# Whole tiles and two-part tiles mixed in the expert stages of a two-layer network

## The chip, the cores and the metric

The kernel runs on one core of a Trainium2 chip. Its engines work side by side and meet at semaphores: TensorE (matmuls into the banks of PSUM, which are `ps0` to `ps7` here), VectorE, ScalarE, GpSimd, and SyncE, which sends most transfers. What counts is the time of one execution on the device in microseconds (us); of several executions the median is given.

## The reference, cut to what matters

Two layers follow each other on 2048 tokens of 256 values, all in float32. Each layer first applies a linear map that depends on the token's batch (low-rank in layer 0, a weighted sum of masked matrices in layer 1), then normalises, then adds a dense block and a routed one, in which each token goes to the two of 6 (layer 0) or 14 (layer 1) experts that its logits favour.

```
logits = xn @ gate_w + gate_b                        # layer 0; layer 1: softmax(xf @ router_w)
tw, ti = top_k(logits, 2)
h  = gelu(xn @ ew1[e] + eb1[e])                      # layer 0, 256 -> 512
eo = h @ ew2[e] + eb2[e]                             # 512 -> 256
...
routed = silu((xn * rms_w[e]) @ w1[e]) @ w2[e]       # layer 1, 256 -> 512 -> 256
w_bot  = sum over g of y[b, g] * weight[g] * mask    # layer 1's linear map
```

In layer 0 the routed sum is turned by four matrix exponentials and mixed with the dense block through a gate; in layer 1 two shared experts are the dense block.

## The kernel before

A *routed stage* (`routed`, once on every engine) doesn't compute every expert for every token. `route` and `queues` on VectorE rank the tokens, count how many picks each expert has, and give each of the 4096 picks a row in a queue in DRAM, where an expert's rows stand together, filled up to a whole number of parts. `scatter` on GpSimd writes the normalised rows there (32 indirect transfers), the stage works through the queue in tiles of 128 rows, and `gather` brings each token's two answers back. Which expert a part belongs to is only known on the chip: VectorE writes it into `table`, and every engine reads the entry it needs into a register (`value_load`) and addresses the weights, all of which lie in `units`, by it.

In layer 0 a part is a whole tile of 128 rows; 37 tiles are enough for any routing. In layer 1 a part is 64 rows, and a tile holds two parts, possibly of two experts; 39 tiles are enough. A tile of two parts uses TensorE's columns in two halves: the first product is computed for each part in matmuls of 64 columns (L1800 to L1808), and the second product for rows 0 to 63 (L1829) and rows 64 to 127 (L1831) with two weights.

The stage is a pipeline over steps k: in step k TensorE computes the first product of tile k-2, turns the rows of tile k (in layer 1 those of two tiles in every other step) and computes the second product of tile k-3. VectorE in the same step copies the first weights of tile k-1 (L1359, in layer 1 L1366 with a factor), adds the bias of the hidden values of tile k-2 (layer 0, L1383) and brings the output of tile k-3 out of PSUM (L1394, L1396); ScalarE applies Gelu or Silu (L911, L916) and, in layer 1, copies the weights of the second part (L903, L918 to L921). SyncE loads the rows (L586) and stores the answers (L622). From step 9 of layer 0 on VectorE also sums the masked weights of layer 1's map, two operations a step (`masked_weights`, L1337 and L1340). GpSimd has multiplied these weights by the mask before, in two operations (L731); their loads are sent in steps 2 to 6.

Each engine's program is its order of work; nothing reorders it. Ahead of layer 0's routed stage TensorE runs a dense block (L1856 and L1872) and the exponentials, while VectorE runs `route` and `queues` and then, in `exponentials`, takes the dense outputs of the first 8 tiles out of PSUM (L1442) between the steps of the polynomials; TensorE's second product of tile j of that block waits until output j-2 has been taken (L1866). Ahead of layer 1's stage TensorE runs the shared experts on the first 9 tiles (L1652, L1668, L1888, L1901) while routing and scatter run.

At the start SyncE sends the constants of the first map as one load (L535), and TensorE runs six matmuls on zeros (two instructions each, L1519) until they are there.

## Time and profile before

| | |
|---|---|
| median of 3 runs | 652.49 us (651.45 to 653.22) |
| the profiled execution | 652.93 us, its span 651.0 us |
| busy, share of the span | TensorE 98%, VectorE 55%, ScalarE 40%, GpSimd 27% |
| mean granted clock of TensorE | 0.997 |
| routed stage of layer 0, first to last matmul | 133.3 to 275.6 us |
| routed stage of layer 1, first to last matmul | 439.3 to 598.1 us |

The profile is one execution. A time is counted from the span's start, the first instruction to the last; the execution's own time is 1.9 us longer. A row's "idle before" is the time in which its engine had nothing running, with what ended it.

### The profile page before, as it was taken

How to read it: one execution, taken by the hardware profiler on the slowest of the kernel's cores; microseconds unless marked ns; L12 is line 12 of the kernel's file. 1: busy time of each engine (PE TensorE's matmuls, PEld its weight loads, DVE VectorE, ACT ScalarE, POOL GpSimd, SP SyncE). 2: the span in 40 equal slices, each digit the busy share in tenths (PEclk: the TensorE clock that was granted, in tenths of full speed). 3: DMA queues.
4: the chain of work that ended last, by engine and by line, in shares of the span. 5: the costliest groups of instructions: out<-in, count | busy, mean ns of one | idle time of the engine just before them, and what ended most of it. 6: DMA issues, size and time to landing. Idle time of an engine off the chain costs nothing. (4 is left out here: it accounts for less than half of the span.)

```text
span 651.0 us, 16849 instructions
## 1 busy us (share of the span) xinstructions
PE 635.6 (98%) x5689; PEld 505.2 (78%) x5690; DVE 356.0 (55%) x927; ACT 258.0 (40%) x532; POOL 178.8 (27%) x237
## 2 busy tenths in 40 slices
PE   9999999998999999999999999998999999999997
PEld 7766678798999999857678747597788888887756
DVE  6655896746777877716567754004344444442054
ACT  2566312212222222131336642216777777774120
POOL 3541577022000000067513407740000000000773
PEclk9999999999999999999999999998999999999999
DMA  8999452494222222189230055522222222221353
GB/s 311 393 396 306 148 161 106 146 143 93 73 72 66 72 73 65 49 311 394 79 129 2 2 195 162 225 82 59 67 64 64 64 64 64 64 64 42 105 164 119
DMA packets 55016, 85.65 MB, mean 132 GB/s; under 512 B 9280, under 2 KB 47040, under 8 KB 51648
## 3 DMA queue, kind: packets, MB, share of 16 engines
q1 hardware_dynamic: 48832, 68.36, 32.7%
q0 software_dynamic: 6144, 16.79, 7.8%
q8 instruction: 21, 0.34, 0.2%
q14 instruction: 19, 0.16, 0.1%
HBM read 54.71 MB, written 30.41 MB: 131 GB/s over the span
## 5 line engine op out<-in xcount | busy, mean ns | idle before, releaser
L1807 PEld LDWEIGHTS ps<-z_all,ring 128*64 128x64 f32 (+1 forms) x3088 | 149.9, 150 | 11.1 <-issue 8.6
L1807 PE MATMUL ps<-z_all,ring 128*64 128x64 f32 (+1 forms) x3088 | 154.3, 235 | 1.8 <-issue 1.8
L745 POOL DMA_INDIRECT z_all<-answer,pos_i x32 | 32.4, 1011 | 298.5 <-DMA answer<-z_all 289.3
L721 POOL DMA_INDIRECT queue<-z_all,pos_i x64 | 64.7, 1011 | 51.9 <-issue 18.9
L1829 PE MATMUL ps<-units,z_all 128*64 x312 | 73.9, 380 | 0.0
L1826 PE MATMUL ps<-units,z_all 128*128 x296 | 70.2, 380 | 0.2 <-issue 0.2
L911 ACT ACTIVATE z_all<-z_all 128x512 f32<-128x512 f32 x37 | 23.3, 630 | 110.5 <-DVE z_all L1383 110.5
L1826 PEld LDWEIGHTS ps<-units,z_all 128*128 128x128 f32 x296 | 53.3, 190 | 6.7 <-issue 0.9
L1831 PE MATMUL ps<-z_all 128*64 128x256 f32 x236 | 57.5, 380 | 0.0
L1396 DVE COPY z_all<-ps 128x256 f32<-128x256 f32 x39 | 16.5, 424 | 68.3 <-PE ps L1831 68.3
L903 ACT ACTIVATE ring<-units,col 128x512 f32 x78 | 51.9, 716 | 4.0 <-PE ps L1901 4.0
L1829 PEld LDWEIGHTS ps<-units,z_all 128*64 128x64 f32 x312 | 39.7, 137 | 14.9 <-issue 0.4
L1513 PE MATMUL ps<-con,z_all 128*128 128x128 f32 x248 | 44.5, 279 | 2.8 <-DMA z_all<-queue 1.9
L1366 DVE TENSOR_SCALAR ring<-units,col 128x512 f32 x78 | 34.4, 483 | 19.6 <-issue 19.6
L1513 PEld LDWEIGHTS ps<-con,z_all 128*128 128x128 f32 x248 | 29.7, 141 | 18.2 <-issue 12.4
L1888 PE MATMUL ps<-znt,units 128*128 128x512 f32 (+2 forms) x128 | 42.2, 488 | 0.5 <-DVE res L1421 0.5
L1872 PE MATMUL ps<-units,ring 128*128 128x256 f32 x192 | 42.3, 379 | 0.0
L1901 PE MATMUL ps<-units,ring 128*128 128x256 f32 x192 | 42.1, 379 | 0.0
L1856 PE MATMUL ps<-znt,units 128*128 128x512 f32 x96 | 41.7, 592 | 0.0
L916 ACT ACTIVATE z_all<-ps 128x512 f32<-128x512 f32 x39 | 23.3, 597 | 46.1 <-PE ps L1807 46.1
L1872 PEld LDWEIGHTS ps<-units,ring 128*128 128x128 f32 x192 | 36.3, 190 | 6.1 <-issue 1.4
L1901 PEld LDWEIGHTS ps<-units,ring 128*128 128x128 f32 x192 | 36.4, 190 | 6.0 <-issue 1.0
(198 smaller groups left out, 1003.4 us busy)
## 6 DMA issues: line engine op xcount, KB each, us to landing
units<-in_units SPq DMA_DIRECT2D x24, 1024.0 KB, 10.3
z_all<-queue SPq DMA_DIRECT2D x76, 128.0 KB, 2.1
answer<-z_all SPq DMA_DIRECT2D x76, 128.0 KB, 1.7
queue<-units SPq DMA_DIRECT2D x1, 4992.0 KB, 18.4
queue<-ring SPq DMA_DIRECT2D x1, 4736.0 KB, 27.8
units<-in_x_cols SPq DMA_DIRECT2D x4, 512.0 KB, 11.5
res<-in_x_rows SPq DMA_DIRECT2D x4, 512.0 KB, 13.7
units<-in_w1c SPq DMA_DIRECT2D x16, 128.0 KB, 4.2
```

The costliest lines, as they stand in the source:

```text
L721: nc.gpsimd.indirect_dma_start(queue[l], bass.IndirectOffsetOnAxis(pos_i[:, k, t:t + 1].bitcast(U32), 0), z_all[:, t, :], None).then_inc(y ...
L903: i = nc.scalar.activation(q_w1[:, s, 1, k * HID:(k + 1) * HID], flat[:, bass.ds(at + k * HID, HID)], ACT.Copy, scale=rms_flat[:, bass.ds( ...
L1366: i = V.tensor_scalar(q_w1[:, s, 0, k * HID:(k + 1) * HID], flat[:, bass.ds(at + k * HID, HID)], rms_flat[:, bass.ds(at // (UNIT // KC) + ...
L1513: return nc.tensor.transpose(to, block, ident)
L1807: i = mm(ps[2 + s][to, c * P + a * SEG[l]:c * P + (a + 1) * SEG[l]], q_w1[:, s, a, at:at + SEG[l]], q_col[:, s, k, of], start=(k == 0), st ...
L1826: i = mm(ps[6 + s][:, 0:D], q_hidc[:, s, c, :], flat[:, bass.ds(at + W2_AT + c * D, D)], start=(c == 0), stop=(c == HC - 1))
L1829: mm(ps[6 + s][0:HALF, 0:D], q_hidc[:, s, c, 0:HALF], flat[:, bass.ds(w2_at + c * D, D)], start=(c == 0), stop=(c == HC - 1))
L1831: i = mm(ps[6 + s][HALF:P, 0:D], q_hidc[:, s, c, HALF:P], second_w2(s, c), start=(c == 0), stop=(c == HC - 1))
L1856: m = mm(ps[2 + c % 4][:, :], units[:, u, at:at + P], znt[:, k, i * BLK:(i + 1) * BLK], start=(k == 0), stop=(k == KC - 1))
L1872: m = mm(ps[6 + j % 2][:, 0:D], hid_col[:, c, j * P:(j + 1) * P], units[:, u, at:at + D], start=(c == 0), stop=(c == 2 * HC - 1))
L1888: m = mm(ps[2 + c % 4][:, 0:n * P], units[:, DENSE_SLOT[1] + c // HC, at:at + P], znt[:, k, first * P:(first + n) * P], start=(k == 0), st ...
L1901: m = mm(ps[late_bank(first + j)][:, 0:D], hid_col[:, c, j * P:(j + 1) * P], units[:, DENSE_SLOT[1] + c // HC, at:at + D], start=(c == 0), ...
```

## The change

Both layers now have two kinds of tile in one queue. Every expert first fills whole tiles, as many as fit; what is left of it goes into parts of 64 rows. The queue has its two-part tiles first, 8 in layer 0 and 20 in layer 1, and behind them a fixed number of whole tiles, 27 and 19, which every routing fills (picks beyond them go into parts). So layer 0 has 35 tiles in place of 37, and layer 1 still 39. `Step` knows how many two-part tiles there are, and every engine takes its old or new path by that; `pipeline` makes up to two loops, one of each kind.

In `queues` the places of the two kinds take a longer chain of small steps on VectorE (`mixed_positions`). A two-part tile of layer 0 has a second copy of first weights and halves of the additions on VectorE, and on ScalarE a copy of the second part's second weights into a spare slot. GpSimd's two mask products become eight each, one for every matrix. SyncE's first load is sent as two, of which the second shares a semaphore with the first columns of x, and there are four warm-up matmuls.

```diff
-WARM_UP = 6
+WARM_UP = 4
...
+def whole_tiles(l):
...
+        return ROWS_IN // P - EXPERTS[l] * (P - 1) // P
...
+    def two_parts(self, lag):
+
+        return self.k - lag < self.split
...
+def pipeline(eng, n, lags, step, split):
+
+
+    at = 0
+    for first, end in ((lags + 2, split), (max(split, 2) + lags, n)):
+        turns = max(0, (end - first) // 2)
+        if turns < 2:
+            continue
+        for k in range(at, first):
+            step(Step(n, k, None, split))
+        with eng.Fori(0, turns) as i:
+            for k in range(2):
+                step(Step(n, first + k, i, split))
+        at = first + 2 * turns
+    for k in range(at, n + lags):
+        step(Step(n, k, None, split))
...
-            sp.dma_start(setup[:, 0:4 * D], lora).then_inc(s_cond, 16)
+            sp.dma_start(setup[:, 0:2 * D], lora[:, 0:2 * D]).then_inc(s_cond, 16)
+            sp.dma_start(setup[:, 2 * D:4 * D], lora[:, 2 * D:4 * D]).then_inc(s_xt[0], 16)
...
-                    nc.gpsimd.tensor_tensor(wfull[:, k, :, :], wfull[:, k, :, :],
-                                            masks[k].unsqueeze(1).broadcast_to([P, B, D]), ALU.mult).then_inc(s_wmul, 1)
+                    for g in range(B):
+                        nc.gpsimd.tensor_tensor(wfull[:, k, g, :], wfull[:, k, g, :], masks[k], ALU.mult).then_inc(s_wmul, 1)
...
+                                at = act.value_load(table[0:1, 0, bass.ds(t * 2 + 1, 1)], min_val=EXPERT_SLOT[0] * UNIT, max_val=top_at)
+                                act.wait_ge(y.hb, t + 1)
+                                nc.scalar.activation(hid, hid, ACT.Gelu)
+                                after(act, y.o, st, HID_LAG, 2)
+                                nc.scalar.copy(spare0[:, s, :], flat[:, bass.ds(at + W2_AT, W2_AT)]).then_inc(y.ha, 1)
...
+                if b == 0:
+                    dve.wait_ge(s_xt[0], 32)
...
-                            at = dve.value_load(table[0:1, 0, bass.ds(t, 1)], min_val=EXPERT_SLOT[l] * UNIT, max_val=top_at)
                             after(dve, y.h, st, W1_LAG, 2)
-                            V.tensor_copy(q_w1[:, s, 0, :], flat[:, bass.ds(at, W2_AT)]).then_inc(y.w1, 1)
+                            for a, entry in enumerate(entries(st, W1_LAG)):
+                                at = dve.value_load(table[0:1, 0, bass.ds(entry, 1)], min_val=EXPERT_SLOT[l] * UNIT, max_val=top_at)
+                                i = V.tensor_copy(q_w1[:, s, a, :], flat[:, bass.ds(at, W2_AT)])
+                            i.then_inc(y.w1, 1)
...
-                    if l == 0 and 0 <= st.k - WACC_FIRST < B * B // 2:
-                        masked_weights(st.k - WACC_FIRST)
+                    if l == 0 and st.k >= WACC_FIRST:
+                        last = st.k == PAIRS[0] + STORE_LAG - 1
+                        for n in range(st.k - WACC_FIRST, B * B // 2 if last else min(st.k - WACC_FIRST + 1, B * B // 2)):
+                            masked_weights(n)
...
-                        for a in range(SEGS[l]):
-                            of = slice(a * SEG[l], (a + 1) * SEG[l])
+                        parts = 2 if st.two_parts(HID_LAG) else 1
+                        n = P // parts
+                        for a in range(parts):
+                            of = slice(a * n, (a + 1) * n)
```

On VectorE, one running step of layer 0's stage in the first eight tiles stood like this: copy of first weights into `ring`, bias addition into `z_all`, output addition, each behind its read of the table.

```order
L1357 TENSOR_LOAD table
L1357 ISA x2
L1359 ISA
L1359 COPY ring<-units 128x1024
L1380 TENSOR_LOAD table
L1380 ISA x2
L1383 ISA
L1383 TENSOR_TENSOR z_all<-ps,eb_col 128x512
L1389 TENSOR_LOAD table
L1389 ISA x2
L1394 ISA
L1394 TENSOR_TENSOR z_all<-ps,z_all 128x256
```

The same step now, up to the first of two bias additions; the second and two output additions of 64x256 follow in the same form.

```order
L1481 TENSOR_LOAD table
L1481 ISA x2
L1482 ISA
L1482 COPY ring<-units 128x1024
L1481 TENSOR_LOAD table
L1481 ISA x2
L1482 ISA
L1482 COPY ring<-units 128x1024
L1510 TENSOR_LOAD table
L1510 ISA x2
L1512 ISA
L1512 TENSOR_TENSOR z_all<-ps,eb_col 128x4x64
```

Six reads and six operations stand where three and three stood.

On VectorE, in the routing of layer 0, the chain from the scanned counts to the places was this (`units` holds the scratch rows of the chain).

```order
L1170 TENSOR_SCALAR units<-units 128x6
L1171 TENSOR_SCALAR units<-units 128x6
L1172 CAST units<-units 128x6
L1173 SCALAR_TENSOR_TENSOR units<-scan_on,units 128x6
L1174 TENSOR_TENSOR units<-units 128x6
L1175 TENSOR_SCALAR units<-units 128x6
L1177 TENSOR_TENSOR units<-units 128x96
L1178 TENSOR_TENSOR units<-units 128x96
L1179 TENSOR_TENSOR units<-units 128x96
```

Now fourteen small steps stand there, of which these are the last four, and six wide ones.

```order
L1259 SCALAR_TENSOR_TENSOR units<-scan_on,units 128x6
L1260 TENSOR_TENSOR units<-units 128x6
L1261 TENSOR_TENSOR units<-units 128x6
L1262 SCALAR_TENSOR_TENSOR units<-units 128x6
L1264 TENSOR_TENSOR units<-units 128x96
L1265 TENSOR_TENSOR units<-units 128x96
L1266 TENSOR_TENSOR units<-units 128x96
L1267 TENSOR_TENSOR units<-units 128x96
L1268 TENSOR_TENSOR units<-units 128x96
L1269 TENSOR_TENSOR units<-units 128x96
```

Eleven steps have come in ahead of the scatter, in layer 1 with 14 and 224 columns in place of 6 and 96.

## Rows read from the trace of the kernel before

**Rows 1.** The page, busy time (share of the span) and instructions of each engine.

```profile
PE 635.6 (98%) x5689; PEld 505.2 (78%) x5690; DVE 356.0 (55%) x927; ACT 258.0 (40%) x532; POOL 178.8 (27%) x237
```

**Rows 2.** Timeline of TensorE, layer 1's stage: start, us, engine, line, operation.

```profile
481.14 0.65 PE L1513 MATMUL ps<-con,z_all 128*128 128x128 f32 x4
...
489.09 0.66 PE L1513 MATMUL ps<-con,z_all 128*128 128x128 f32 x4
```

**Rows 3.** Timeline of TensorE, layer 0's stage.

```profile
248.04 1.95 PE L1807 MATMUL ps<-z_all,ring 128*128 128x128 f32 x16
...
251.77 1.95 PE L1807 MATMUL ps<-z_all,ring 128*128 128x128 f32 x16
```

**Rows 4.** Timeline of TensorE, layer 0's stage; in brackets its idle time before.

```profile
157.92 2.02 PE L1807 MATMUL ps<-z_all,ring 128*128 128x128 f32 x16 [1.79 <-issue]
```

**Rows 5.** Timeline of VectorE, the same stretch.

```profile
149.36 0.69 DVE L1359 COPY ring<-units 128x1024 f32 x1 [0.33 <-issue]
...
153.09 4.74 DVE L1359 COPY ring<-units 128x1024 f32 x1 [0.33 <-issue]
```

**Rows 6.** Timeline of GpSimd: an addition of 256 columns, and a mask product.

```profile
49.57 0.72 POOL L705 TENSOR_TENSOR res<-ring,res 128x256 f32<-128x256 f32 x1
...
152.76 4.52 POOL L731 TENSOR_TENSOR units<-units,row 128x2048 f32<-128x2048 f32 x1 [6.51 <-DMA units<-in_w1c]
```

**Rows 7.** Timeline of TensorE, the start of layer 1's stage.

```profile
439.31 0.60 PE L1513 MATMUL ps<-con,z_all 128*128 128x128 f32 x4
441.78 0.44 PE L1513 MATMUL ps<-con,z_all 128*128 128x128 f32 x2 [1.87 <-DMA z_all<-queue]
```

**Rows 8.** VectorE's sequencer at L1357, a table read: ns min/median/max, first and last start.

```profile
L1357 DVEq TENSOR_LOAD <-table x37: 298/303/321, 128.8 to 267.1; - x37
L1357 DVEq FUSED_REGOPS  x37: 190/190/190, 129.1 to 267.5; - x37
```

**Rows 9.** Timeline of VectorE, layer 0's routing and the additions behind it.

```profile
66.17 0.17 DVE L1170 TENSOR_SCALAR units<-units 128x6 int32<-128x6 f32 x1
...
67.41 0.26 DVE L1177 TENSOR_TENSOR units<-units 128x96 f32<-128x96 f32 x1
67.70 0.26 DVE L1178 TENSOR_TENSOR units<-units 128x96 f32<-128x96 f32 x1
...
90.31 0.41 DVE L1442 TENSOR_TENSOR units<-ps,row 128x256 f32<-128x256 f32 x1
...
94.37 0.41 DVE L1442 TENSOR_TENSOR units<-ps,row 128x256 f32<-128x256 f32 x1
```

**Rows 10.** Timeline of ScalarE, a tile of layer 1.

```profile
445.74 0.60 ACT L916 ACTIVATE z_all<-ps 128x512 f32<-128x512 f32 x1 [2.83 <-PE ps L1807]
446.23 1.04 ACT L918 COPY z_all<-units 128x1024 f32 x1
```

**Rows 11.** Timeline of TensorE, layer 0's dense block, second products.

```profile
85.06 13.98 PE L1872 MATMUL ps<-units,ring 128*128 128x256 f32 x64
```

**Rows 12.** Timeline of VectorE, layer 1's routing.

```profile
386.35 0.17 DVE L1170 TENSOR_SCALAR units<-units 128x14 int32<-128x14 f32 x1
...
387.61 0.39 DVE L1177 TENSOR_TENSOR units<-units 128x224 f32<-128x224 f32 x1
388.03 0.39 DVE L1178 TENSOR_TENSOR units<-units 128x224 f32<-128x224 f32 x1
```

**Rows 13.** Timeline of SyncE's transfers, layer 1.

```profile
433.94 16.26 SPq L586 DMA_DIRECT2D z_all<-queue  x6
```

**Rows 14.** Timeline of VectorE at the start of the span.

```profile
7.12 0.69 DVE L991 TENSOR_TENSOR units<-ps,units 128x512 f32<-128x512 f32 x1 [0.50 <-PE ps L1533]
```

**Rows 15.** Timeline of TensorE at the start of the span.

```profile
1.19 4.95 PE L1519 MATMUL ps<-ring 128*128 128x256 f32 x12 [1.19 <-DVE ring L994]
```

**Rows 16.** Stretches: us, busy time of each engine, granted clock, DMA share, GB/s.

```profile
443.00:444.00 1.00, 1.00 (x26) 1.00 (x24) 0.08 (x1) 0.00 (x0) 0.00 (x0) 0.50 0.44 125
...
158.00:160.00 2.00, 2.00 (x18) 2.00 (x19) 1.35 (x3) 0.89 (x2) 0.00 (x0) 1.00 0.13 40
```

More of the change, by code:

```diff
@@ L57, with split_tiles @@
 EXPERT_SLOT = (10, 2)
[L60 to L61 removed]
 HALF = P // 2
[L65 to L71 removed]
+MIXED = (True, True)
+ROWS_IN = TOPK * T
+def whole_tiles(l):
+    if MIXED[l]:
+        return ROWS_IN // P - EXPERTS[l] * (P - 1) // P
+    return (ROWS_IN + EXPERTS[l] * (P - 1)) // P if l == 0 else 0
+def split_tiles(l):
+    if l == 0 and not MIXED[l]:
+        return 0
+    rest = ROWS_IN - whole_tiles(l) * P
+    return -(-((rest + EXPERTS[l] * (HALF - 1)) // HALF) // 2)
+WHOLE = tuple(whole_tiles(l) for l in range(2))
+SPLIT = tuple(split_tiles(l) for l in range(2))
+PAIRS = tuple(WHOLE[l] + SPLIT[l] for l in range(2))
+TILES = tuple(WHOLE[l] + 2 * SPLIT[l] for l in range(2))
 assert all(n % 2 for n in PAIRS)
@@ L516, in two_layers, with entries @@
         UNITS1_LATE = (6, 7, 4, 5, 10, 11)
+        def entries(st, lag):
+            t = st.tile(lag)
+            return (t * 2, t * 2 + 1) if st.two_parts(lag) else (t + st.split,)
         def late_bank(t):
@@ L1150, in route, with place @@
                 return ch, te, et, both, tot, first, other, cum, e2, den, w_a, w_b
+            def place(l, ch, te, tot, first, other, cum):
+                for k, v in enumerate((first, other)):
+                    ch.then(V.tensor_tensor(te(v), te(v), te(tot), ALU.mult))
+                    ch.then(V.tensor_reduce(cum[:, k * NT:(k + 1) * NT], te(v), AX.X, ALU.add))
+                    ch.then(V.tensor_copy(pos_i[:, k, :], cum[:, k * NT:(k + 1) * NT]))
+                assert ch.k == POS_STEP[l], ch.k
@@ new lines, in mixed_table @@
+            def mixed_table(l, ch, ends_split, ends_whole):
+                E, NQ = EXPERTS[l], TILES[l]
+                every = scratch[l].rearrange("p a n -> p (a n)")
+                ch.then(V.tensor_scalar(ends_split, ends_split, 1.0 / HALF, None, ALU.mult))
+                ch.then(V.tensor_scalar(ends_whole, ends_whole, 1.0 / P, None, ALU.mult))
+                at_or_before = every[:, 0:NQ * E].rearrange("p (q e) -> p q e", e=E)
+                for at, n, ends in ((0, 2 * SPLIT[l], ends_split), (2 * SPLIT[l], WHOLE[l], ends_whole)):
+                    ch.did(V.tensor_tensor(at_or_before[:, at:at + n, :], iota_t[:, 0:n].unsqueeze(2).broadcast_to([P, n, E]),
+                                           ends.unsqueeze(1).broadcast_to([P, n, E]), ALU.is_ge))
+                ch.wait()
+                fill_table(l, ch, every, at_or_before)
@@ new lines, in fill_table @@
+            def fill_table(l, ch, every, at_or_before):
+                E, NQ = EXPERTS[l], TILES[l]
+                which = every[:, NQ * E:NQ * E + NQ]
+                ch.then(V.tensor_reduce(which, at_or_before, AX.X, ALU.add))
+                ch.then(V.tensor_scalar(which, which, float(E - 1), None, ALU.min))
+                ch.then(V.tensor_scalar(table[:, 0, 0:NQ], which, float(UNIT), float(EXPERT_SLOT[l] * UNIT), ALU.mult, ALU.add))
+                step_of, base = ((HC, 0), (KC, EXPERT_SLOT[1] * KC))[l]
+                ch.then(V.tensor_scalar(table[:, 1, 0:NQ], which, float(step_of), float(base), ALU.mult, ALU.add))
+                assert ch.k == ROUTE_STEPS[l], ch.k
@@ L1169, in queues @@
                 tiles_i = tiles_i.bitcast(I32)
-                ch.then(V.tensor_scalar(tiles_i, count, float(SEG[l] - 1), None, ALU.add))
-                ch.then(V.tensor_scalar(tiles_i, tiles_i, SEG[l].bit_length() - 1, None, ALU.logical_shift_right))
+                if MIXED[l]:
+                    mixed_positions(l, ch, te, et, tot, cum, before, count)
+                    ends_split, ends_whole = mixed_ends(l)
+                    place(l, ch, te, tot, first, other, cum)
+                    gates(l, ch, te, e2, den, w_a, w_b)
+                    mixed_table(l, ch, ends_split, ends_whole)
+                    return
+                n = P if SPLIT[l] == 0 else HALF
+                ch.then(V.tensor_scalar(tiles_i, count, float(n - 1), None, ALU.add))
+                ch.then(V.tensor_scalar(tiles_i, tiles_i, n.bit_length() - 1, None, ALU.logical_shift_right))
                 ch.then(V.tensor_copy(tiles, tiles_i))
@@ L1393, in step @@
                         if l == 0:
-                            i = V.tensor_tensor(q_out[:, s, :], ps[6 + s][:, 0:D], eb2_sb[:, bass.ds(at * (D // HC), D)], ALU.add)
+                            parts = entries(st, OUT_LAG)
+                            n = P // len(parts)
+                            for a, entry in enumerate(parts):
+                                at = dve.value_load(table[0:1, 1, bass.ds(entry, 1)], min_val=0, max_val=(EXPERTS[0] - 1) * HC)
+                                of = slice(a * n, (a + 1) * n)
+                                i = V.tensor_tensor(q_out[of, s, :], ps[6 + s][of, 0:D], eb2_sb[of, bass.ds(at * (D // HC), D)], ALU.add)
                         else:
```

182 lines of the change are left out of this document (103 added, 79 removed).

## The prediction

> **What bounds the kernel now.** The page comes first: TensorE is busy for 98% of the span, VectorE for 55%, ScalarE for 40%, GpSimd for 27% [rows 1]. A busy share says little by itself, so the timeline of TensorE comes next, in the two stages that the change rewrites. In the routed stage of layer 1 a pattern repeats: four transposes, then two tiles. From one group of four transposes to the next, 481.14 to 489.09, are 7.95 us [rows 2], so a tile of two 64-row parts takes 3.98 us. In the routed stage of layer 0, where each tile is a whole one of 128 rows, the first products of two tiles in a row start at 248.04 and 251.77 [rows 3]: 3.73 us a tile. In both, one matmul follows the other without a gap that belongs to another engine; so the stages last as long as their matmuls, and the price of a tile is what TensorE spends on it. That is the lever of the change: 37 and 39 tiles at these prices are 138 and 155 us of the 651.
>
> Then the exceptions. TensorE stood still once inside layer 0's stage, 1.79 us before 157.92 [rows 4]. VectorE's copy of first weights that it needed had started at 153.09 and taken 4.74 us where its like take 0.69 [rows 5], and it ended just after GpSimd's mask product of 152.76, 4.52 us long [rows 6]. And it stood still for 1.87 us ahead of the third tile's transposes in layer 1, for a transfer that is only sent once the first tile's rows have been turned [rows 7].
>
> **Tiles of layer 1.** The count stays 39, but 19 become whole. A whole tile does the same products in fewer and wider matmuls. Its price is that of layer 0's tile: 3.98 - 3.73 = 0.24 us less, times 19: **-4.6**. The copies that ScalarE made for the second part fall away with it, so no other engine gets closer. The Trainium skill (TensorEngine Tiling, Theoretical Speedup) says that columns split in two run up to twice as fast in parallel, which would leave nothing between two halves and a whole, and this term at 0; its Key Properties add that changing the tiling mode drains TensorE, which is a cost that whole tiles don't have. The rows side with the second.
>
> **Tiles of layer 0.** 37 become 35: two fewer, 2 x 3.73 = **-7.5**. Eight of the 35 are now of two parts and cost TensorE 0.24 more each: **+1.9**.
>
> These eight also ask more of the other engines. VectorE makes two copies of first weights a tile rather than one, two bias additions and two output additions, and each of the six first reads a table entry into a register: 0.30 and 0.19 us [rows 8], and I allow 0.09 for the steps up to the instruction: 0.58. Six are 3.5 us of its sequencer in a tile of 3.98. In the new order the reads of the additions stand behind the waits, not ahead of them. Count it through: from the end of a tile's first product, read 0.58, add about 0.42 (256 elements from PSUM take 0.41 [rows 9]), read again beside it and add again, done after 1.7; then the activation and, 0.49 after its start, a copy of 1024 of the second part's weights, 1.04 (layer 1 has both in this form [rows 10]): 3.4 with the signals between. In the running stage TensorE has a transpose, a second product, the next first product and a transpose to do meanwhile, some 4.2 us, and VectorE, still at the copies, comes to the addition about 0.5 late: it just fits. At the start it doesn't: between the first two tiles there is no second product yet, 2.3 us of cover against 3.4: **+1.1** (0.5 to 2).
>
> **Short masks.** The two products of 4.52 us become sixteen of 256 columns, about 0.73 each, as GpSimd's additions of that width [rows 6]. The stall of 1.79 goes: **-1.8**. In its place each of VectorE's copies that falls beside them may wait for one short product. Eight of them, with the copies between, last some 7 us, two steps; twice that is four steps with two copies each, all in the stage of two-part tiles where VectorE has nothing to spare. At 0.35 us a copy (half a short product) that is 2.8; I let half reach TensorE, as every other step has a little slack: **+1.4** (0 to 2.8).
>
> **Longer routing.** The chain that turns counts into queue places gains 11 steps, and the table 3 more. In layer 0 six of the small steps took 1.24, from 66.17 to 67.41, so 0.21 each; a wide one 0.29 [rows 9]. Eight small and three wide more, and then two small and one comparison more: 1.7 + 0.9 + 0.6 = 3.1 us. Everything that VectorE does behind it moves by that, up to the additions that free the banks of the dense block: the rows show no idle time ahead of them. TensorE's second products of that block (64 matmuls, 13.98 us, four groups of 3.45 from 85.06 [rows 11]) wait for these: the third group, due at 91.96, for the addition at 90.31, the fourth, due at 95.41, for that at 94.37, done at 94.8 [rows 9]. So the slack is 1.2 and 0.6, and 3.1 - 0.6 = **+2.6** reach TensorE: about 2.0 ahead of the third group and 0.6 ahead of the fourth. The addition that follows the block has its own slack then. GpSimd's scatter goes 2.5 later with it, but it ends well before the dense block's exponentials do, and its rows are read only behind these.
>
> In layer 1 the same 11 steps take 8 x 0.21 + 3 x 0.42 = 2.9 [rows 12]. All of that delays the scatter of 32, after which SyncE sends the first two tiles' rows at 433.94 [rows 13]. They land some 2 us later and are wanted at 439.31 [rows 7]: 3.4 of cover, so **0**, but only 0.4 is left (0 to +0.5). The wait of 1.87 behind it stays. The table, too, ends some 2.8 later. Behind it wait SyncE's weight load, wanted only by the stage, and VectorE's additions, the last of which waits for TensorE longer than that.
>
> **Other edits.** Sending the first load as two lets VectorE start earlier, but its addition at 7.12, which TensorE's first rows wait for, needs the second half and, now, the columns of x behind it [rows 14]: 0 (-0.5 to +0.3). Eight warm-up matmuls in place of twelve leave TensorE with less to do early. The twelve take 4.95 us, 0.41 each [rows 15], twice what such matmuls take later, so the clock comes up at their end; if it came up later, 5 us of work at that pace in place of half would cost up to 2 more. I take 0. The two mask-weighted sums left over at the end of layer 0's stage run beside the dense products that follow, a block as long as that of [rows 11]: 0.
>
> **Clock.** In layer 1, after the wait of 1.87 us, the granted clock stands at 0.50, which is 1.2 GHz, for about 3 us; after the stall of 1.79 in layer 0 it stayed at 1.00 [rows 16]. Such a drop costs about 1.6 us (half of 3.2). So a pause of this length sometimes costs it, and the new 2.0 us pause in layer 0 may too, while the one in layer 1 may not next time. I take them as equal: 0 (-1.6 to +1.6).
>
> **Sum.** -4.6 - 7.5 + 1.9 + 1.1 - 1.8 + 1.4 + 2.6 = -6.9. The profiled execution has a span of 651.0 and a time of 652.9, 0.4 above the median of the runs, 652.5. From the one 646.0, from the other 645.6; I say **645.6**.
>
> **Rivals.** (1) The new pause in layer 0 drops the clock and that of layer 1 does so too: 1.6 more, 647.2. For it: the 0.50 above. Against: one pause of two did nothing. (2) VectorE slips between the short masks and the start-up is covered: the +1.4 and most of +1.1 go, 643.3. For it: its copies take 0.69 and GpSimd is otherwise idle; against: the 3.5 us of reads. (3) VectorE becomes the bound in all of layer 0: two-part steps at 4.4 (+3.4), and the later steps, with its sums of 1.4 us and a read now behind the wait, at 3.8 (+1.6): 650.6, no measurable change. Against: VectorE is busy for 55% of the span and idles in these steps too. (4) Two halves side by side cost no more than a whole, and the 0.24 between the layers has another cause (other waits, other registers); -4.6 and +1.9 vanish: 648.3. Against: 3.98 and 3.73, each over dozens of tiles without a gap. By the first rule of the Trainium skill above (TensorEngine Tiling, Theoretical Speedup) it would go this way. (5) **Slower:** GpSimd doesn't yield between its short products. No row shows two in a row, so it can be. Then a copy waits for all eight, 5.8 us, once for each half, with nothing spare on VectorE: +11.6 for the +1.4, 655.8. It decides from 4.2 us a half on, where -8.3 is used up. The Trainium skill (SBUF — State Buffer, SBUF: two separate sides) speaks against it: GpSimd and VectorE share a pair of ports that one instruction holds to its end, so a copy would wait for one product; this trace shows the blocking, by the copy of 4.74 us, but not who goes next.
>
> **How the numbers follow.** My forecast 0.55, (1) 0.2, (2) 0.11, (3) 0.08, (4) 0.03, (5) 0.03. The range goes down to 642.2 (no wait from masks, a covered start, no drop of the clock) and up to 649.6 (masks at 2.8, a drop more, half a us in layer 1 and a slower start). A measurement of this kernel tells 0.3%, about 2 us, from no change. Faster by more, below 650.5: all but (3) and (5) and their neighbours, 0.92; within 0.05; slower 0.03.
>
> **What would show it.** Right would be: 3.98 us a tile for the first twenty of layer 1 and 3.73 for the rest; 35 tiles in layer 0; a pause of 2 us ahead of the third group of the dense block; no stall of 1.8 beside a mask product but several of 0.2 to 0.7 in the first ten steps, and one of 1.1 at the second product of the first tile; SyncE's first loads in layer 1 landing just before 439's counterpart. Wrong would make it: copies of several us beside short masks; gaps at every two-part tile of layer 0; a pause longer than 2 us in layer 1.

## The result

| | before | after |
|---|---|---|
| median of 11 runs, us | 652.14 (650.38 to 653.82) | 649.99 (648.78 to 651.86) |
| ratio to before | | 0.9966 (0.9954 to 0.9977) |
| profiled execution: time, span, us | 652.93, 651.0 | 649.95, 648.1 |
| TensorE busy, us | 635.6 | 626.4 |
| VectorE busy, us | 356.0 | 365.4 |

The change gains 2.2 us where 6.9 were forecast, and 649.99 lies just above the range that ended at 649.6. It stands nearest to the third rival, 650.6, which had a chance of 0.08, but only half of what that rival described came about. TensorE lost 9.2 us of work, but only 2.9 of them left the span: the rest became waiting. The sections below go through the program in order of time.

**The start.** Timeline of TensorE, then of VectorE, in the changed kernel (start, us, engine, line, operation; in brackets the idle time before, and what ended it):

```profile
9.19 1.10 PE L1734 MATMUL ps<-units 128*128 128x256 f32 x4 [2.04 <-DVE units L1037]
```

```profile
8.35 0.69 DVE L1037 TENSOR_TENSOR units<-ps,units 128x512 f32<-128x512 f32 x1 [2.99 <-DMA units<-in_x_cols]
```

The first products of x began at 7.95 before. Now VectorE's first weight addition waits for the columns of x, since these share a semaphore with the second half of the first load, and TensorE waits for the addition: 1.24 later in this execution, 1.25 at the dense block.

**The dense block of layer 0** [rows 11 before]. Timeline of TensorE:

```profile
86.31 7.07 PE L2008 MATMUL ps<-units,ring 128*128 128x256 f32 x32
94.74 3.72 PE L2008 MATMUL ps<-units,ring 128*128 128x256 f32 x16 [1.36 <-DVE units L1576]
98.81 3.72 PE L2008 MATMUL ps<-units,ring 128*128 128x256 f32 x16 [0.34 <-DVE units L1576]
```

The two waits stand where they were forecast, ahead of the third group and of the fourth, and are shorter: 1.36 and 0.34 for 2.0 and 0.6. From the start of the block to the transposes behind it are 102.36 - 86.31 = 16.05 where it was 13.81: 2.24 more.

**Layer 0's routed stage.** Three rows of the kernel before that were not shown yet (first tile, and the products behind the last), and the same of the changed one with the two-part tiles between:

```profile
133.31 2.00 PE L1807 MATMUL ps<-z_all,ring 128*128 128x128 f32 x16
...
165.46 1.95 PE L1807 MATMUL ps<-z_all,ring 128*128 128x128 f32 x16
...
275.62 13.90 PE L1856 MATMUL ps<-znt,units 128*128 128x512 f32 x32
```

```profile
136.50 2.08 PE L1943 MATMUL ps<-z_all,ring 128*64 128x64 f32 x64
...
142.38 0.42 PE L1965 MATMUL ps<-units,z_all 128*64 x1 [1.01 <-ACT units L951]
...
150.34 2.04 PE L1943 MATMUL ps<-z_all,ring 128*64 128x64 f32 x64
...
154.45 2.03 PE L1943 MATMUL ps<-z_all,ring 128*64 128x64 f32 x64
...
157.29 0.42 PE L1965 MATMUL ps<-units,z_all 128*64 x1 [0.43 <-ACT units L951]
...
164.58 2.08 PE L1943 MATMUL ps<-z_all,ring 128*64 128x64 f32 x64 [0.66 <-issue]
...
173.53 2.05 PE L1943 MATMUL ps<-z_all,ring 128*128 128x128 f32 x16
...
276.03 1.99 PE L1962 MATMUL ps<-units,z_all 128*128 x8 [0.65 <-ACT z_all L945]
277.85 13.90 PE L1992 MATMUL ps<-znt,units 128*128 128x512 f32 x32
```

The stage lasts 141.35 after 142.31: 1.0 gained in place of 4.9. The first eight tiles take 37.03 (136.50 to 173.53) where they took 32.15 (133.31 to 165.46, the stall of [rows 4] in them): +4.9 in place of +2.6. The rest, 27 tiles for 29, takes 104.32 for 110.16: -5.8 in place of -7.5. Even the step without any gap, 150.34 to 154.45, is 4.11 long, not 3.98; and from the fourth tile on nearly every one waits for ScalarE's copy, or for VectorE.

**What VectorE does there.** Its timeline over one step and, for the two bias additions of this step, the table reads on its sequencer and the additions (ns min/median/max, first and last start):

```profile
152.83 1.44 DVE L1482 COPY ring<-units 128x1024 f32 x2 [0.34 <-issue]
154.39 0.42 DVE L1512 TENSOR_TENSOR z_all<-ps,eb_col 128x256 f32<-128x256 f32 x1
155.13 0.42 DVE L1512 TENSOR_TENSOR z_all<-ps,eb_col 128x256 f32<-128x256 f32 x1 [0.31 <-issue]
155.97 0.42 DVE L1526 TENSOR_TENSOR z_all<-ps,z_all 64x256 f32<-64x256 f32 x1 [0.42 <-issue]
156.74 0.43 DVE L1526 TENSOR_TENSOR z_all<-ps,z_all 64x256 f32<-64x256 f32 x1 [0.36 <-issue]
157.50 1.43 DVE L1482 COPY ring<-units 128x1024 f32 x2 [0.33 <-issue]
```

```profile
L1510 DVEq TENSOR_LOAD <-table x2: 298/302/305, 153.7 to 154.4; - x2
L1512 DVE TENSOR_TENSOR z_all<-ps,eb_col x2: 425/425/425, 154.4 to 155.1; 128x256 f32<-128x256 f32 x2
```

A step is 4.67 long (152.83 to 157.50; the next starts at 162.17), longer than TensorE's 4.11. No row of it waits for another engine: each addition of 0.42 starts 0.74 to 0.84 after the one before, and the gap ends with its own table read ("issue" means that the profile shows nothing to wait for). The read doesn't wait for the addition before it to end: the second one starts at 154.4, when the first addition starts, which then runs for 0.42. In series the two additions would stand some 1.0 apart (0.42 and the forecast's 0.58), and they stand 0.74 apart. So it is the sequencer that sets the pace, with one read and one instruction after the other; the engine's own work runs beside it. VectorE is the bound of the two-part tiles, though its busy share in these steps is only 6.2 of 9.34, as the row of that stretch has it:

```profile
152.83:162.17 9.34, 8.43 (x166) 6.59 (x166) 6.17 (x12) 3.67 (x6) 2.19 (x4) 1.00 0.60 118
```

**Layer 1.** Two groups of transposes among the two-part tiles, two among the whole ones, and the first products behind the stage; ahead of them the same first and last row of the kernel before:

```profile
449.40 0.66 PE L1513 MATMUL ps<-con,z_all 128*128 128x128 f32 x4
...
597.99 10.59 PE L1888 MATMUL ps<-znt,units 128*128 128x384 f32 x32
```

```profile
443.95 0.44 PE L1647 MATMUL ps<-con,z_all 128*128 128x128 f32 x2 [1.82 <-DMA z_all<-queue]
...
450.24 0.66 PE L1647 MATMUL ps<-con,z_all 128*128 128x128 f32 x4
...
481.94 0.66 PE L1647 MATMUL ps<-con,z_all 128*128 128x128 f32 x4
...
489.86 0.66 PE L1647 MATMUL ps<-con,z_all 128*128 128x128 f32 x4
...
559.29 0.60 PE L1647 MATMUL ps<-con,z_all 128*128 128x128 f32 x4
...
566.76 0.60 PE L1647 MATMUL ps<-con,z_all 128*128 128x128 f32 x4
...
594.40 10.48 PE L2024 MATMUL ps<-znt,units 128*128 128x384 f32 x32
```

Two two-part tiles take 7.92, two whole ones 7.47. From the second group of transposes to the end of the stage are 144.16 after 148.59: -4.4, as forecast. The wait of 1.82 stays, as said [rows 7 before]. What follows it was not the same, though: in the kernel before the granted clock fell to 0.50 [rows 16], and here it stays:

```profile
444.00:445.00 1.00, 1.00 (x24) 0.83 (x26) 1.00 (x4) 1.00 (x2) 0.00 (x0) 1.00 0.03 8
```

That is 1.4 us in favour of the profiled execution of after: from the start of the transposes to the second group of them are 8.72 (441.52 to 450.24) in place of 10.09 (439.31 to 449.40).

Summed for the two profiled executions: start +1.25, dense block and the way to the stage +1.9 (2.24 less 0.3), stage of layer 0 -1.0, clock -1.4, tiles of layer 1 -4.4; and +0.7 at the very end, where the time from 594.40 or 597.99 to the end of the span is 53.7 after 53.0. That makes -2.9. The last is scatter in the time of the gathers: 52.7 to 53.3 in the ten runs below.

### The profile page after: what moved, and what is told of

It reads as the page before. It is cut to its first block and busy times, and to the rows that moved or that the text cites. A ratio compares the mean times of both kernels' runs of the same rounds, so it can differ in the third digit from the quotient of the medians.

```text
span 648.1 us, 15148 instructions
## 1 busy us (share of the span) xinstructions
PE 626.4 (97%) x5017; PEld 498.1 (77%) x5018; DVE 365.4 (56%) x973; ACT 221.9 (34%) x470; POOL 186.8 (29%) x251
## 5 line engine op out<-in xcount | busy, mean ns | idle before, releaser
L1943 PEld LDWEIGHTS ps<-z_all,ring 128*64 128x64 f32 (+1 forms) x2528 | 143.9, 154 | 9.5 <-issue 6.1
L1943 PE MATMUL ps<-z_all,ring 128*64 128x64 f32 (+1 forms) x2528 | 147.9, 238 | 1.1 <-issue 0.7
L1962 PE MATMUL ps<-units,z_all 128*128 x368 | 87.0, 380 | 0.6 <-ACT z_all L945 0.6
L1962 PEld LDWEIGHTS ps<-units,z_all 128*128 128x128 f32 x368 | 66.4, 190 | 8.2 <-issue 1.0
L1965 PE MATMUL ps<-units,z_all 128*64 x224 | 53.4, 381 | 2.4 <-ACT units L951 2.4
L945 ACT ACTIVATE z_all<-z_all 128x512 f32<-128x512 f32 x27 | 17.0, 630 | 76.7 <-DVE z_all L1512 76.7
L1965 PEld LDWEIGHTS ps<-units,z_all 128*64 128x64 f32 x224 | 28.5, 137 | 16.0 <-issue 4.0
L1462 DVE SCALAR_TENSOR_TENSOR units<-units,top 128x512 f32<-128x512 f32 x56 | 39.1, 745 | 0.0
L1555 DVE TENSOR_TENSOR res<-ps,res 128x256 f32<-128x256 f32 x16 | 6.4, 422 | 55.8 <-PE ps L2037 52.6
L1001 ACT ACTIVATE ring<-ps 128x512 f32<-128x512 f32 (+2 forms) x32 | 15.7, 492 | 64.4 <-PE ps L2024 64.4
```

What stands on the lines that cost most here:

```text
L1462: V.scalar_tensor_tensor(to, of, by, to, ALU.mult, ALU.add).then_inc(s_wacc, 1)
L1943: i = mm(ps[2 + s][to, c * P + a * n:c * P + (a + 1) * n], q_w1[:, s, a, at:at + n], q_col[:, s, k, of], start=(k == 0), stop=(k == KC - 1))
L1962: i = mm(ps[6 + s][:, 0:D], q_hidc[:, s, c, :], flat[:, bass.ds(w2_at + c * D, D)], start=(c == 0), stop=(c == HC - 1))
L1965: mm(ps[6 + s][0:HALF, 0:D], q_hidc[:, s, c, 0:HALF], flat[:, bass.ds(w2_at + c * D, D)], start=(c == 0), stop=(c == HC - 1))
```

## The experiments

Theory A: in layer 0's two-part tiles the six table reads fill VectorE's time, so that it sets the pace. Theory B: the waits there come from something else, the mask products, the start of the stage, or the place of the reads. Every ratio is to the kernel before, run on the same chip; the changed kernel's own is 0.9966. The runs come from different chips, on which the median of the kernel before lay between 651.45 and 652.14, so small differences between rows are better read from the ratios. In the runs on the dense block, on the early edits and on layer 0's worth, A and B are the two theories that the expectation names there.

| | median, us | ratio | interval |
|---|---|---|---|
| layer 0 alone | 653.80 | 1.0030 | 1.002 to 1.004 |
| layer 1 alone | 649.39 | 0.9962 | 0.9949 to 0.9974 |
| entries kept | 646.53 | 0.9921 | 0.9905 to 0.9937 |
| two more reads | 658.38 | 1.0101 | 1.0075 to 1.0126 |
| reads ahead of the waits | 648.96 | 0.9953 | 0.9939 to 0.9966 |
| long masks | 650.12 | 0.9986 | 0.9972 to 0.9999 |
| start and dense block | 648.09 | 0.9938 | 0.9922 to 0.9953 |
| early edits undone | 649.62 | 0.9974 | 0.9964 to 0.9984 |
| all together | 642.11 | 0.9857 | 0.9842 to 0.9871 |
| together, layer 1 alone | 646.32 | 0.9909 | 0.9893 to 0.9925 |

**Layer 0 alone, layer 1 alone.**

```diff
-MIXED = (True, True)
+MIXED = (True, False)
...
-        ROUTE_STEPS = (46, 50)
-        POS_STEP = (35, 34)
+        ROUTE_STEPS = (46, 36)
+        POS_STEP = (35, 23)
```

> The changed kernel with layer 1 as before (39 tiles of two parts, its old routing of 36 steps), layer 0 mixed. Against the kernel before. By the forecast: -7.5 + 1.9 + 1.1 - 1.8 + 1.4 + 2.6 = -2.3, so 650. By the reading of the changed kernel's trace: layer 0's stage gains only 1.0, its routing costs 1.9, the start of the program 1.3: +2.2, so 654.5, slower than before.

Measured: 653.8, **slower** than before by 2.0 (0.3%). So two tiles fewer in layer 0 are paid back and more. Layer 1 alone is the same edit with the flags and steps the other way round (and the loop over layer 0's tiles begins a step later, as it did before the change; without that its engines wait for one another for ever).

> The changed kernel with layer 0 as before (37 whole tiles, its old routing of 32 steps), layer 1 mixed; short masks and the early edits stay. Against the kernel before. By the forecast: -4.6 for layer 1's tiles, -1.8 for the stall beside a mask product, 0 for the rest: 645.5. By the reading of the changed kernel's trace: -4.4 for the tiles, -1.8 for the stall, +0.1 to +1.3 at the start, +0.7 at the end of layer 0's stage (table reads behind the waits), +0.7 at the tail: 647.2 to 648.4. With layer 0 alone 2.0 slower than before (the run of it), the two should add up to the whole change, so -4.1: 647.8.

Measured: 649.4, a gain of 2.4, less than any of the expected figures; its profiled execution had the drop of the clock in layer 1, and two waits of 0.5 beside the short masks in place of the stall of 1.8. The two runs don't add up to the whole (+2.0 - 2.4 for -2.2). The edits that both hold count twice, but among these are a gain (the long stall) as well as costs (the start, the reads behind the waits), so this alone is not shown to be the reason.

**Entries kept.** The output additions of a two-part tile use the entries that its bias additions read one step earlier.

```diff
+                kept = {}
...
+                            if len(parts) == 2:
+                                kept[entry] = at
...
-                                at = dve.value_load(table[0:1, 1, bass.ds(entry, 1)], min_val=0, max_val=(EXPERTS[0] - 1) * HC)
+                                at = kept.pop(entry) if entry in kept else dve.value_load(
+                                    table[0:1, 1, bass.ds(entry, 1)], min_val=0, max_val=(EXPERTS[0] - 1) * HC)
```

> The changed kernel, in which VectorE's output additions of layer 0's two-part tiles use the table entry that the bias additions a step earlier have read: four reads a tile in place of six. Theory A: in a two-part tile VectorE is the bound, six instructions that each wait some 0.76 us for their own read, 4.67 us a step; with two of them at 0.42 the step is 4.0, which is TensorE's own, and some 3 to 4.5 us go: 646 to 647. Theory B: the waits there come from the short mask products and from the start of the stage; then VectorE has slack and no more than 0.5 goes: 649.5.

Measured: 646.5, 2.9 (by the ratios) to 3.5 (by the medians) less than the changed kernel. VectorE's timeline in this kernel:

```profile
151.30 1.44 DVE L1484 COPY ring<-units 128x1024 f32 x2
152.93 0.42 DVE L1516 TENSOR_TENSOR z_all<-ps,eb_col 128x256 f32<-128x256 f32 x1 [0.19 <-issue]
153.66 0.42 DVE L1516 TENSOR_TENSOR z_all<-ps,eb_col 128x256 f32<-128x256 f32 x1 [0.31 <-issue]
154.50 0.86 DVE L1531 TENSOR_TENSOR z_all<-ps,z_all 64x256 f32<-64x256 f32 x2 [0.41 <-PE ps L1972]
155.40 1.43 DVE L1484 COPY ring<-units 128x1024 f32 x2
```

The output additions now stand in one piece of 0.86 and wait for TensorE (0.41), no longer TensorE for them. The step is 4.10, TensorE's own, through all eight tiles; these take 34.50 in place of 37.03, and of TensorE's waits there only the 1.0 at the first tile is left. The sixteen short masks still run beside them. Theory A.

**Two more reads.** The dose raised: one unused read more ahead of each bias addition, eight a tile.

```diff
+                            if len(parts) == 2:
+                                dve.value_load(table[0:1, 1, bass.ds(entry, 1)], min_val=0, max_val=(EXPERTS[0] - 1) * HC)
                             of = slice(a * n, (a + 1) * n)
```

> The changed kernel with two more table reads in each of layer 0's two-part steps, one ahead of each bias addition, whose results nothing uses: eight reads a tile in place of six. Theory A (the reads fill VectorE's time): the step goes from 4.67 to 4.67 + 2 x 0.57 = 5.8, 1.1 more for each of eight tiles: +8 to +9, 658.5. Theory B (what binds is the additions and copies and the signals between engines, and the reads go beside them): +1 at most, 651.

Measured: 658.4, next to the number of theory A (658.5). From one pair of copies to the next are 5.89 in this kernel:

```profile
156.65 1.44 DVE L1482 COPY ring<-units 128x1024 f32 x2 [0.34 <-issue]
158.82 0.42 DVE L1514 TENSOR_TENSOR z_all<-ps,eb_col 128x256 f32<-128x256 f32 x1 [0.74 <-PE ps L1969]
...
162.54 1.43 DVE L1482 COPY ring<-units 128x1024 f32 x2 [0.33 <-issue]
```

With 4, 6 and 8 reads a step is 4.10 (TensorE's pace), 4.67 and 5.89. Two reads more cost 1.22, so a read that no instruction uses holds the sequencer for 0.61. Six of them are 3.7 of the 4.67; what is left, 0.17 for each of the six instructions, is what these take there themselves (an estimate from the two runs).

**Reads ahead of the waits.** As many reads, each moved ahead of the wait that it stood behind; the bias additions as an example (the copies and the output additions in the same way).

```diff
+                        ats = [dve.value_load(table[0:1, 1, bass.ds(entry, 1)], min_val=0, max_val=(EXPERTS[0] - 1) * HC) for entry in parts]
                         dve.wait_ge(y.h, t + 1)
                         after(dve, y.o, st, HID_LAG, 2)
-                        for a, entry in enumerate(parts):
-                            at = dve.value_load(table[0:1, 1, bass.ds(entry, 1)], min_val=0, max_val=(EXPERTS[0] - 1) * HC)
+                        for a, (entry, at) in enumerate(zip(parts, ats)):
```

> The changed kernel with every table read of VectorE in layer 0's tiles ahead of the wait that it now stands behind; as many reads as before. Theory A: in two-part tiles VectorE's time is used up by six reads, wherever they stand; only the wait of 0.65 ahead of the last second product goes, and some 0.3 at the first tile: 649. Theory B: it is the reads' place behind the waits that makes TensorE wait; then 3 to 4 us go: 646.5.

Measured: 649.0, about 0.9 less by the ratios, with intervals that overlap; the 3 to 4 of theory B didn't come. VectorE's timeline in this kernel:

```profile
152.38 1.29 DVE L1483 COPY ring<-units 128x1024 f32 x2 [0.69 <-issue]
154.08 0.76 DVE L1513 TENSOR_TENSOR z_all<-ps,eb_col 128x256 f32<-128x256 f32 x2 [0.41 <-issue]
155.68 0.86 DVE L1528 TENSOR_TENSOR z_all<-ps,z_all 64x256 f32<-64x256 f32 x2 [0.84 <-PE ps L1969]
157.21 1.30 DVE L1483 COPY ring<-units 128x1024 f32 x2 [0.67 <-PE ps L1945]
```

Each pair of additions now stands in one piece, and the step is 4.83 long all the same: as many reads fill it, wherever they stand. What went is the wait ahead of the last second product, 0.65 in the changed kernel: the last two now stand in one piece.

```profile
272.51 3.78 PE L1964 MATMUL ps<-units,z_all 128*128 x16
```

**Long masks.** GpSimd's two products of 2048 columns again, in place of sixteen short ones.

```diff
-                    for g in range(B):
-                        nc.gpsimd.tensor_tensor(wfull[:, k, g, :], wfull[:, k, g, :], masks[k], ALU.mult).then_inc(s_wmul, 1)
+                    nc.gpsimd.tensor_tensor(wfull[:, k, :, :], wfull[:, k, :, :],
+                                            masks[k].unsqueeze(1).broadcast_to([P, B, D]), ALU.mult).then_inc(s_wmul, 1)
...
-                    dve.wait_ge(s_wmul, 1 + KC * B)
+                    dve.wait_ge(s_wmul, 1 + KC)
```

> The changed kernel with GpSimd's two mask products of 2048 columns in place of sixteen of 256. Theory A: the long products hold VectorE's copies as before (4.05 us each time), the short ones held them 0.7 and 0.9 us, and VectorE is the bound of the two-part tiles, so all of the difference comes through: +3.3 if one long product meets a copy, +6.5 if both do: 653.3 to 656.5. Theory B: the waits of the two-part tiles come from the products as such, 5 to 6 us for each set in whatever form: no change, 650.

Measured: 650.1. By the ratios it is 0.2% slower than the changed kernel, with intervals that overlap: neither the 3.3 or 6.5 of theory A nor, in the trace, nothing. The eight tiles take 38.21, 1.2 more than with short masks. VectorE's timeline beside the first product (144.47, 4.54 us long):

```profile
145.64 4.51 DVE L1482 COPY ring<-units 128x1024 f32 x2 [0.33 <-issue]
150.18 0.69 DVE L1542 COPY rot<-ps 128x512 f32<-128x512 f32 x1
150.79 0.74 DVE L1512 TENSOR_TENSOR z_all<-ps,eb_col 128x256 f32<-128x256 f32 x2
151.45 0.85 DVE L1526 TENSOR_TENSOR z_all<-ps,z_all 64x256 f32<-64x256 f32 x2
```

The pair of copies lost 3.1 (4.51 for 1.43), but behind it both pairs of additions stand in one piece: the reads of the first pair were made while the first copy was held (they start at 147.3 and 148.4), those of the second beside the copies behind it (149.5 and 150.3). So much of the hold was time that the reads would have taken anyway. In the changed kernel the short products hold a pair for 0.7 (2.11, at 146.65) and for 0.9 (2.30, at 162.17).

**Start and dense block.** The second half of the first load gets a semaphore of its own; the additions that free the banks of the dense block stand earlier.

```diff
-            sp.dma_start(setup[:, 2 * D:4 * D], lora[:, 2 * D:4 * D]).then_inc(s_xt[0], 16)
+            sp.dma_start(setup[:, 2 * D:4 * D], lora[:, 2 * D:4 * D]).then_inc(s_base, 16)
...
-                    dve.wait_ge(s_xt[0], 32)
+                    dve.wait_ge(s_base, 16)
...
-                for g in LATER:
+                for n, g in enumerate(LATER):
+                    if n == GENS // 2:
+                        take_abel(GROUP)
+                        use_abel(GROUP)
...
-                take_abel(GROUP)
-                use_abel(GROUP)
+                take_abel(GROUP + 1)
+                use_abel(GROUP + 1)
...
-                for t in range(GROUP + 1, 2 * GROUP):
+                for t in range(GROUP + 2, 2 * GROUP):
```

> The changed kernel with two edits far apart: the second half of the first load has a semaphore of its own, so that the first weight addition doesn't wait for the columns of x; and ahead of layer 0's stage VectorE's fifth and sixth additions of the dense block stand some polynomial steps earlier in its order, so that they free TensorE's banks in time. Theory A: the start gives back 0.9 to 1.5 (TensorE's first product of x near 8.1 in place of 9.19), and TensorE's waits of 1.36 and 0.34 in the dense block go, with what they cost 2.2: 646.6. Theory B: VectorE is late by as much in all it does there, so the wait only moves to the polynomial's products behind the block: 648.8.

Measured: 648.1, 1.9 less, between the two and nearer to B. The run doesn't tell the two edits apart. The products of x started at 8.44, now behind the load of x itself. The 64 second products of the dense block ran in one piece of 13.98, but 1.28 of the wait moved to the transposes behind them, which need the last of these additions:

```profile
85.62 13.98 PE L2012 MATMUL ps<-units,ring 128*128 128x256 f32 x64
...
101.32 1.50 PE L1651 MATMUL ps<-con,units 128*128 128x128 f32 x12 [1.28 <-DVE units L1580]
```

**Early edits undone.** One first load, twelve warm-up matmuls.

```diff
-WARM_UP = 4
+WARM_UP = 6
...
-            sp.dma_start(setup[:, 0:2 * D], lora[:, 0:2 * D]).then_inc(s_cond, 16)
-            sp.dma_start(setup[:, 2 * D:4 * D], lora[:, 2 * D:4 * D]).then_inc(s_xt[0], 16)
+            sp.dma_start(setup[:, 0:4 * D], lora).then_inc(s_cond, 16)
...
-                if b == 0:
-                    dve.wait_ge(s_xt[0], 32)
```

> The changed kernel with the two early edits undone: the first load is one, and twelve warm-up matmuls run. Theory A (the trace of the changed kernel: the first weight addition waits for the columns of x): 0.3 to 1.2 less, 649.2. Theory B (the columns of x land when they land, in some executions later than in others, and TensorE waits for them anyway): no change, 650.

Measured: 649.6, no difference that the intervals show. The products of x start at 8.03 here. With the edits in they started at 7.70 to 9.19 in the profiles of seven kernels (the changed one, the runs above that keep the edits, and the one with two more reads); with a semaphore of its own, at 8.44, 7.78 and 6.94. So the 1.25 of the changed kernel's profile is the end of a scatter whose middle is near 0.3.

**All together.** Entries of all of layer 0's tiles read once, ahead of the bias's wait, and kept; the semaphore; and in the dense block the four additions each ahead of the work that uses them:

```diff
+                    if n == GENS // 2:
+                        take_abel(GROUP)
...
-                take_abel(GROUP)
-                use_abel(GROUP)
+                take_abel(GROUP + 1)
...
-                for t in range(GROUP + 1, 2 * GROUP):
+                for t in range(GROUP + 2, 2 * GROUP):
                     take_abel(t)
+                for t in range(GROUP, 2 * GROUP):
                     use_abel(t)
```

> The changed kernel with the entries of all of layer 0's tiles read once, for the bias, ahead of the wait, and kept for the output additions; the second half of the first load with a semaphore of its own; and VectorE's last four additions of the dense block each ahead of the work that uses them, the fifth six polynomial steps earlier. By theory A: -3.3 (two-part tiles at TensorE's pace), -0.7 (the last second product), -0.1 to -0.8 (start), -2.2 (dense block): 643 to 643.7. If the wait of the dense block only moves on, as it did in part with the smaller edit: 644.5.

Measured: **642.1**, a ratio of 0.9857 (0.9842 to 0.9871): faster than both kernels. Timeline of TensorE:

```profile
85.48 13.98 PE L2015 MATMUL ps<-units,ring 128*128 128x256 f32 x64
...
100.07 1.50 PE L1654 MATMUL ps<-con,units 128*128 128x128 f32 x12 [0.17 <-issue]
...
133.46 2.09 PE L1950 MATMUL ps<-z_all,ring 128*64 128x64 f32 x64
...
271.00 13.90 PE L1999 MATMUL ps<-znt,units 128*128 128x512 f32 x32
```

The dense block has no wait left beyond the 0.17 that it had before the change, and layer 0's stage lasts 137.54, 4.8 less than before the change.

**Together, layer 1 alone.** The same, with layer 0 as before (the flags and steps of the run on layer 1).

> The kernel of the run with all the mendings together, but with layer 0 as before the change (37 whole tiles, its routing of 32 steps): layer 1 mixed, entries read once and ahead of the wait, the first load's second half on a semaphore of its own, the additions of the dense block ahead. It asks what layer 0's mixing is worth once VectorE keeps up. Theory A (35 tiles, eight of them at 4.11 where a whole one takes 3.73, one wait of 1.0 at the first: -7.5 + 3.0 + 1.0, and routing that costs nothing once the additions stand earlier): this kernel is 3.5 slower than the one with all together, so 645.6. Theory B (the mixing of layer 0 is paid back by what else VectorE has to do there): no more than 1 slower, 643.

Measured: 646.3, 4.2 slower than all together (3.4 by the ratios), as theory A has it: mixing layer 0 is worth that once VectorE keeps up, while in the change as made it adds nothing to what layer 1 gives (0.9966 with it, 0.9962 without).

## Why the prediction failed

The step that failed is the price of a read with its instruction, 0.58: "Six are 3.5 us of its sequencer in a tile of 3.98", and from it "it just fits". That the sequencer was the thing to count was right, and so was counting it beside the engine's own work. The size was wrong: from one instruction's start to the next are 0.74 to 0.84, and six are 4.67, more than the 3.98 of the forecast and than the 4.11 that TensorE really takes. What was too small is the 0.09 allowed "for the steps up to the instruction": load and address arithmetic are 0.49, so the rest is 0.25 and more. The kernel before showed it: its first read at L1357 starts at 128.8 [rows 8], and the copy that uses it (L1359) at 129.5, 0.7 later.

The third rival had VectorE as the bound, with 4.4 for the two-part steps, and was put at 0.08 on the ground that VectorE is busy for 55% of the span. That was the wrong view: a read isn't counted as busy, so VectorE showed 66% in the very steps that it bound. The rival's other half, whole tiles at 3.8, didn't come: from the fourth whole tile on nearly all take 3.73 (264.46 to 268.19, for one). That its 650.6 lies so near to the result is in part luck.

Term by term, in us, against the two profiled executions. The +2.5 is what the first eight tiles gave back when the entries were kept (37.03 to 34.50); the +1.1 is what the first three whole tiles take above 3.73 each (173.53 to 185.78).

| term | forecast | found |
|---|---|---|
| 19 whole tiles in layer 1 | -4.6 | -4.4 |
| two tiles fewer in layer 0 | -7.5 | -7.5 (3.73 a tile held) |
| eight two-part tiles on TensorE | +1.9 | +3.0 (4.11 a tile) |
| start of the stage | +1.1 | +1.0 |
| stall beside a mask product | -1.8 | -1.8 |
| short masks | +1.4 | within the next |
| VectorE late in two-part tiles | 0 | +2.5 |
| its arrears in the first whole tiles | 0 | +1.1 |
| end of the stage | 0 | +0.7 |
| longer routing, layer 0 | +2.6 | +1.9 |
| start of the program | 0 | +1.25 (near +0.3 in the middle) |
| layer 1's first rows | 0 | 0 |
| end of the program (gathers) | not in the sum | +0.7 by chance |
| clock | 0 | -1.4 by chance |

- **Two-part tiles** were priced from layer 1, where two tiles share one group of four transposes. In layer 0 each has its own pair, so TensorE changes between whole and halved tiles twice as often: 4.11 in place of 3.96 (7.92 / 2). For whole tiles the pairs cost nothing, 3.73 in both layers, so the changes are the likely cost of the 0.15 a tile; no run varies them alone. The Trainium skill (TensorEngine Tiling (Array Packing), Key Properties) says that a change of the mode drains TensorE. The rows fit: from a pair of transposes to the product behind it are 0.36 between halved tiles of layer 0 (152.31 to 152.67) and 0.22 between whole ones (183.83 to 184.05).
- **Masks.** With two reads fewer the short masks let nothing through to TensorE (entries kept). With them, the holds of 0.7 and 0.9 add to an engine that has no time left. The fifth rival is excluded: no pair of copies waits for eight products.
- **Reads behind the waits** were seen, and counted at the first tile only. At the last tile they delay VectorE's output addition by 0.56 and, through the mask sum behind it, the last bias addition: 0.7, gone in the run with the reads ahead.
- **Routing** cost what it did where it was forecast, 1.9 in place of 2.6. Layer 1's first rows went as said: the stage's first transposes wait for nothing.
- **Start of the program.** The forecast named the wait for the columns of x, but not that the addition then stands between their landing and TensorE, which puts the two in a row. The middle of seven profiles, near +0.3, is still within its range of -0.5 to +0.3; the 1.25 of the profiled execution isn't.
- **Clock.** The drop was taken as equal in both, and the first rival saw one behind the new pause in layer 0's dense block; none came there. In the profiled executions the drop wasn't equal, so these differ by 2.9 where the medians differ by 2.2.

## What to carry to other kernels

Before work is moved to an engine, count its time per step from its sequencer too: register reads and what follows them don't show in its busy share, and here an instruction with its own read took some 0.74 to 0.84 of the sequencer, an addition of 0.42 and a copy of 0.69 alike. Take that price from the distance of the starts in a trace, not from the parts that have a row. Read a table entry once and keep it where the steps are written out; it cost two dictionary lines here and gave 3 us. And take the price of a tile from a stage with the same neighbours: the same halves cost 3.96 beside one kind of transposes and 4.11 beside another.

## What the runs showed of the hardware

- On VectorE a read of a table entry into a register held the sequencer for 0.61 us (two unused ones made a step 1.22 longer), and reads run beside the instruction before them: at 154.4 a read and an addition of 0.42 start together.
- While a copy of VectorE is held, its sequencer goes on: with the long masks the reads of the next two additions were made during a hold of 3.1 us. The two pairs of copies that were held lost 3.1 and 1.5 us, with the short masks 0.7 and 0.9, and the eight tiles took only 1.2 us more. The Trainium skill (Perfetto Trace Analysis, Per-instruction lifecycle) says that VectorE's instructions pass from the sequencer into a queue and on into the engine; the rows agree with a sequencer that runs ahead.
- Behind the same pause of 1.8 to 2.0 us ahead of layer 1's third tile the granted clock fell from 1.00 to 0.50, which is 1.2 GHz, in five of the twelve profiled executions (before, layer 1 alone, reads ahead, all together, and together with layer 1 alone), and didn't fall there in the others. In two of the others it fell elsewhere: with two more reads behind a pause of 2.29 us at layer 0's first tile, and in the run on start and dense block within the exponentials, after waits of 0.54 and 0.41 us. A drop costs about 1.4 us, two thirds of what the change gains. What decides, no run shows.
